# Score products and output projection as pairs of 64-row tiles

### Which function is being tuned?

```python
def attention(x):                       # x: 16 x 512 x 128, normalised
    q, k, v = (x @ w.T + b for w, b in ((wq_w, wq_b), (wk_w, wk_b), (wv_w, wv_b)))
    q, k, v = (split_heads(t, 2, 64) for t in (q, k, v))       # b h s d
    logits = einsum('bhik,bhjk->bhij', q, k) / 8.0
    A = softmax(logits, axis=-1)
    preout = merge_heads(einsum('bhij,bhjd->bhid', A, v))
    return preout @ wo_w.T + wo_b

x = x + attention(layernorm(x))
u = fp4(layernorm(x))
h = silu(u @ fp4(w_gate).T) * (u @ fp4(w_up).T)
x = x + fp4(h) @ fp4(w_down).T
```

### Which lines change?

The zero-padded copies of q and of the projection weights are gone. q of both heads lies in one tile qT, and a score product reads 64 rows of it and of kT: head 0 in rows 0 to 63 into ps_score0, head 1 in rows 64 to 127 into ps_score1, one behind the other. Slot s now means query block s // 2 and head s % 2. Both products of a pair are issued at one place, after both exponentials of the pair before; the orders of VectorE and ScalarE stay as they were. The output projection of a token block becomes two 64-row products, each head into its own bank (before, one product with 256 columns). Small parts of the diff (memsets, set-up waits) are left out.

```diff
@@ -106,7 +105,7 @@
         x_norm = sb("x_norm", [P, T, D])
         x_normT = sb("x_normT", [P, S])
 
-        q_head = [sb(f"q_head{h}", [P, S]) for h in range(H)]
+        qT = sb("qT", [P, S])
         kT = sb("kT", [P, S])
         v = sb("v", [P, T, D])
         neg_max = sb("neg_max", [P, SLOTS])
...
@@ -211,6 +210,11 @@
 
             return T * b + t + 1
 
+        def column(s):
+
+            qt, h = divmod(s, H)
+            return h * T + qt
+
         def blocks(ap):
             return ap.rearrange("p (b k) -> p b k", k=FP4_BLOCK)
 
...
@@ -417,11 +418,8 @@
             def copy_q(b):
 
                 wait(act, q_psum, b + 1)
-                for h in range(H):
-                    rows = slice(h * DH, (h + 1) * DH)
-                    ins = act.activation(q_head[h][rows, :], ps_q[rows, :], ACT.Identity,
-                                         bias=bq_scaled[rows, :], scale=LOGIT_SCALE)
-                ins.then_inc(q_done, 1)
+                act.activation(qT[:, :], ps_q[:, :], ACT.Identity, bias=bq_scaled[:, :],
+                               scale=LOGIT_SCALE).then_inc(q_done, 1)
 
             def copy_k(b):
                 wait(act, k_psum, b + 1)
...
@@ -443,6 +441,7 @@
                                ACT.Copy).then_inc(ffn_weights_done, 1)
 
             def exponential(b, s):
+                c = column(s)
                 if isinstance(b, int) and b == 1 and s == 0:
                     copy_ffn_weights()
                 wait(act, max_done[s], b + 1)
...
@@ -450,11 +449,11 @@
                     wait(act, probsT_psum[s - 2], b + 1)
                 else:
                     wait(act, probsT_psum[SLOTS - 2 + s], b)
-                act.activation(probs[s % 2][:, :], ps_score[s % 2][:, :], ACT.Exp, bias=neg_max[:, s:s + 1],
-                               accum_out=row_sum[:, s:s + 1]).then_inc(probs_done[s], 1)
+                act.activation(probs[s % 2][:, :], ps_score[s % 2][:, :], ACT.Exp, bias=neg_max[:, c:c + 1],
+                               accum_out=row_sum[:, c:c + 1]).then_inc(probs_done[s], 1)
 
             def copy_probsT(b, s):
-                h, qt = divmod(s, T)
+                qt, h = divmod(s, H)
                 wait(act, probsT_psum[s], b + 1)
                 act.activation(probsT[:, h, :, qt * P:(qt + 1) * P],
                                ps_probsT[s % 2][:, :].rearrange("p (k q) -> p k q", k=T),
...
@@ -610,7 +604,8 @@
 
             def row_max(b, s):
                 wait(dve, score_psum[s], b + 1)
-                dve.tensor_reduce(neg_max[:, s:s + 1], ps_score[s % 2][:, :], AX.X, ALU.max,
+                c = column(s)
+                dve.tensor_reduce(neg_max[:, c:c + 1], ps_score[s % 2][:, :], AX.X, ALU.max,
                                   negate=True).then_inc(max_done[s], 1)
                 if isinstance(b, int) and b == 0 and s < 6:
                     round_ffn_weights(s)
...
@@ -623,19 +618,17 @@
             def add_head0(b):
                 wait(dve, inv_sum_done, b + 1)
                 wait(dve, x_bias_done, b + 1)
+                wait(dve, proj_psum[0], b + 1)
                 for t in range(T):
-                    if t % 2 == 0:
-                        wait(dve, proj_psum[t // 2], b + 1)
-                    c = (t % 2) * H * D
-                    ins = dve.scalar_tensor_tensor(x_half[:, t, :], ps_proj[t // 2][:, c:c + D], inv_sum[:, t:t + 1],
+                    ins = dve.scalar_tensor_tensor(x_half[:, t, :], ps_proj[0][:, t * D:(t + 1) * D], inv_sum[:, t:t + 1],
                                                    x_bias[:, t, :], ALU.mult, ALU.add)
                 ins.then_inc(proj_head0, 1)
 
             def add_head1(b):
                 wait(dve, proj_head0, b + 1)
+                wait(dve, proj_psum[1], b + 1)
                 for t in range(T):
-                    c = (t % 2) * H * D + D
-                    ins = dve.scalar_tensor_tensor(x_mid[:, t, :], ps_proj[t // 2][:, c:c + D], inv_sum[:, T + t:T + t + 1],
+                    ins = dve.scalar_tensor_tensor(x_mid[:, t, :], ps_proj[1][:, t * D:(t + 1) * D], inv_sum[:, T + t:T + t + 1],
                                                    x_half[:, t, :], ALU.mult, ALU.add)
                 ins.then_inc(x_mid_done, 1)
 
...
@@ -899,17 +892,19 @@
                                     start=True, stop=True)
                 ins.then_inc(v_psum, 1)
 
-            def scores(b, s):
-                h, qt = divmod(s, T)
-                if isinstance(b, int) and b == 1 and s == 0:
+            def scores(b, qt):
+
+                if isinstance(b, int) and b == 1 and qt == 0:
                     transpose_ffn_weights()
-                if isinstance(b, int) and b == 0 and s == 1:
+                if isinstance(b, int) and b == 0 and qt == 0:
                     pe.wait_ge(out_bias_done, 1)
-                if s == 0:
+                if qt == 0:
                     wait(pe, q_done, b + 1)
                     wait(pe, k_done, b + 1)
-                pe.matmul(ps_score[s % 2][:, :], q_head[h][:, qt * P:(qt + 1) * P], kT[:, :],
-                          start=True, stop=True).then_inc(score_psum[s], 1)
+                for h in range(H):
+                    rows = slice(h * DH, (h + 1) * DH)
+                    pe.matmul(ps_score[h][:, :], qT[rows, qt * P:(qt + 1) * P], kT[rows, :],
+                              start=True, stop=True).then_inc(score_psum[H * qt + h], 1)
 
             def transpose_probs(b, s):
                 wait(pe, probs_done[s], b + 1)
...
@@ -928,14 +923,16 @@
                 if k == T - 1:
                     ins.then_inc(attn_psum, 1)
 
-            def project_out(b, half):
+            def project_out(b):
 
                 wait(pe, attn_done, b + 1)
-                for t in (2 * half, 2 * half + 1):
-                    c = (t % 2) * H * D
-                    ins = pe.matmul(ps_proj[half][:, c:c + H * D], attnT[:, t * P:(t + 1) * P],
-                                    wo_heads[:, :, :].rearrange("p h d -> p (h d)"), start=True, stop=True)
-                ins.then_inc(proj_psum[half], 1)
+                for t in range(T):
+                    for h in range(H):
+                        rows = slice(h * DH, (h + 1) * DH)
+                        ins = pe.matmul(ps_proj[h][:, t * D:(t + 1) * D], attnT[rows, t * P:(t + 1) * P],
+                                        woT[rows, :], start=True, stop=True)
+                        if t == T - 1:
+                            ins.then_inc(proj_psum[h], 1)
 
             def transpose_u(b):
                 wait(pe, u_fp4_done, b + 1)
...
@@ -980,9 +977,7 @@
                 if has(1):
                     if has(2):
                         wait(pe, gated_done, nth(n - 2, 2))
-                    project_out(n - 1, 0)
-                    wait(pe, attn_done, n)
-                    project_out(n - 1, 1)
+                    project_out(n - 1)
                 if has(0):
                     wait(pe, x_normT_done, n + 1)
                     project_k(n)
...
@@ -1002,10 +997,8 @@
                 if has(0):
                     if has(1):
                         wait(pe, probs_done[6], n)
+                        wait(pe, probs_done[7], n)
                     scores(n, 0)
-                    if has(1):
-                        wait(pe, probs_done[7], n)
-                    scores(n, 1)
                 if has(2):
                     if has(0):
                         wait(pe, v_done, n + 1)
...
@@ -1024,12 +1017,11 @@
                     transpose_hidden(n - 2, 1)
                 if has(0):
                     wait(pe, probs_done[0], n + 1)
-                    scores(n, 2)
+                    wait(pe, probs_done[1], n + 1)
+                    scores(n, 1)
                     if has(1):
                         wait(pe, probsT_done[6], n)
                     transpose_probs(n, 0)
-                    wait(pe, probs_done[1], n + 1)
-                    scores(n, 3)
                     if has(1):
                         wait(pe, probsT_done[7], n)
                     transpose_probs(n, 1)
...
@@ -1038,26 +1030,24 @@
                     down_product(n - 2, 0)
                 if has(0):
                     wait(pe, probs_done[2], n + 1)
-                    scores(n, 4)
+                    wait(pe, probs_done[3], n + 1)
+                    scores(n, 2)
                     wait(pe, probsT_done[0], n + 1)
                     transpose_probs(n, 2)
                 if has(2):
                     down_product(n - 2, 1)
                 if has(0):
-                    wait(pe, probs_done[3], n + 1)
-                    scores(n, 5)
                     wait(pe, probsT_done[1], n + 1)
                     transpose_probs(n, 3)
                     wait(pe, probs_done[4], n + 1)
-                    scores(n, 6)
+                    wait(pe, probs_done[5], n + 1)
+                    scores(n, 3)
                     wait(pe, probsT_done[2], n + 1)
```

(13 more changed lines are left out.)

### Where does the old version spend its time?

One profiled execution on the slowest core, in us unless ns is written; L12 is line 12 of the kernel. 1 busy time (PEld: TensorE's weight loads), 2 busy tenths in 40 slices (PEclk: granted clock), 3 DMA queues, 4 the chain that ended last, 5 costly groups with the idle time before them and its releaser, 6 DMA issues.

```text
span 544.9 us, 8485 instructions
## 1 busy us (share of the span) xinstructions
PE 498.0 (91%) x2321; PEld 298.0 (55%) x2321; DVE 449.3 (82%) x1265; ACT 295.0 (54%) x710; POOL 377.1 (69%) x477
## 2 busy tenths in 40 slices
PE   3978999999999999999999999999999999998575
PEld 2444465565556565565565565565555566564444
DVE  4636798888979898888979898898979888888875
ACT  1545656574646556474656566474656567472121
POOL 5023587787878777787878777787878777885450
PEclk9989999999999999999999999999999999999676
DMA  3000000100000010100000010100000010000000
GB/s 93 4 0 22 0 21 2 38 1 21 19 19 19 0 38 0 38 0 19 19 19 19 0 38 0 38 0 19 19 19 19 0 38 0 19 0 19 0 20 20
DMA packets 18863, 9.34 MB, mean 17 GB/s; under 512 B 1122, under 2 KB 18851, under 8 KB 18851
## 3 DMA queue, kind: packets, MB, share of 16 engines
q1 hardware_dynamic: 18850, 9.20, 5.9%
HBM read 5.00 MB, written 4.19 MB: 17 GB/s over the span
## 4 chain that ended last, share of the span: by engine, by line
PE 40%; DVE 32%; POOL 15%; issue 10%; ACT 2%; SPq 1%; DMA 0%; POOLq 0%; DVEq 0%; ACTq 0%
PE ps_a L926 11%; DVE neg_max L613 6%; PE ps_gate L949 5%; PE ps_up L952 5%; POOL u L314 5%; PE ps_b L963 4%; PE ps_score L911 4%; PE ps_probsT L917 4%; DVE x_half L630 3%; DVE u_m L690 3%; DVE u_m L695 3%; POOL rstd L305 3%; DVE hid_scale L728 2%; POOL hid_v L361 2%; POOL hid_v L346 2%
## 5 line engine op out<-in xcount | busy, mean ns | idle before, releaser
L911 PE MATMUL ps_score<-kT,q_head 128*128 128x512 f32 x256 | 133.8, 614 | 15.5 <-ACT probs L453 13.2
L453 ACT ACTIVATE probs<-ps_score,neg_max 128x512 f32<-128x512 f32 x128 | 88.0, 688 | 84.8 <-DVE neg_max L613 84.7
L917 PEld LDWEIGHTS ps_probsT<-ident,probs 128*128 128x128 f32 x512 | 62.3, 141 | 59.7 <-issue 43.5
L613 DVE TENSOR_REDUCE neg_max<-ps_score 128x1 f32<-128x512 f32 x128 | 84.1, 667 | 10.5 <-PE ps_score L911 10.3
L917 PE MATMUL ps_probsT<-ident,probs 128*128 128x128 f32 x512 | 77.2, 273 | 1.7 <-ACT probs L453 1.7
L354 POOL TENSOR_TENSOR hid_v<-hid_v,hid_m 128x352 f32<-128x352 f32 x62 | 57.6, 928 | 27.3 <-DVE hid_m L747 27.3
L459 ACT ACTIVATE probsT<-ps_probsT 128x512 f32<-128x512 f32 x128 | 73.9, 594 | 0.4 <-PE ps_probsT L917 0.3
L346 POOL TENSOR_TENSOR hid_v<-hid,hid_inv 128x352 f32<-128x352 f32 x62 | 48.6, 784 | 32.6 <-DVE hid_inv L733 32.6
L479 ACT ACTIVATE tanh_g<-ps_gate 128x352 f32<-128x352 f32 x64 | 29.6, 462 | 74.5 <-PE ps_gate L949 74.3
L926 PE MATMUL ps_a<-probsT,v 128*64 128x512 f32 x256 | 63.5, 619 | 0.8 <-ACT probsT L459 0.8
L911 PEld LDWEIGHTS ps_score<-kT,q_head 128*128 128x128 f32 x256 | 40.7, 189 | 39.3 <-ACT probs L453 27.3
(11 more groups left out here) (121 smaller groups left out, 893.3 us busy)
## 6 DMA issues: line engine op xcount, KB each, us to landing
x_in<-in_x SPq DMA_DIRECT2D x16, 256.0 KB, 2.8
out_x<-y SPq DMA_DIRECT2D x16, 256.0 KB, 2.3
fw<-in_w_down SPq DMA_DIRECT2D x1, 176.0 KB, 2.4
fw<-in_w_gate SPq DMA_DIRECT2D x2, 64.0 KB, 1.8
fw<-in_w_up SPq DMA_DIRECT2D x2, 64.0 KB, 2.0
w_raw<-in_wq_w SPq DMA_DIRECT2D x1, 64.0 KB
w_raw<-in_wk_w SPq DMA_DIRECT2D x1, 64.0 KB
w_raw<-in_wv_w SPq DMA_DIRECT2D x1, 64.0 KB
```

The source lines that it names most:

```text
L453: act.activation(probs[s % 2][:, :], ps_score[s % 2][:, :], ACT.Exp, bias=neg_max[:, s:s + 1], accum_out=row_sum[:, s:s + 1]).then_inc(pro ...
L613: dve.tensor_reduce(neg_max[:, s:s + 1], ps_score[s % 2][:, :], AX.X, ALU.max, negate=True).then_inc(max_done[s], 1)
L911: pe.matmul(ps_score[s % 2][:, :], q_head[h][:, qt * P:(qt + 1) * P], kT[:, :], start=True, stop=True).then_inc(score_psum[s], 1)
L917: ins = pe.transpose(ps_probsT[s % 2][:, k * P:(k + 1) * P], probs[s % 2][:, k * P:(k + 1) * P], ident[:, :])
```

### What were the times without the change?

| what | value |
|---|---|
| median of 3 runs | 547.67 us (546.92 to 547.67) |
| span of the profiled execution | 544.9 us |
| TensorE (PE) busy | 498.0 us, 91% |
| VectorE (DVE) busy | 449.3 us, 82% |
| ScalarE (ACT) busy | 295.0 us, 54% |
| GpSimd (POOL) busy | 377.1 us, 69% |
| chain that ended last | PE 40%, DVE 32%, POOL 15%, issue 10%, ACT 2% |

### What was expected?

It took the ring of scores, maxima and exponentials as the bound, with VectorE and ScalarE pacing TensorE; 39 to 45 us lost over 13 loop steps, plus a few us in the first three, gave 590 us, range 563 to 606.

### Faster or slower?

Change in run time: +10.8%.

The changed kernel takes 606.5 us (median of 4 runs, 604.0 to 608.5) against 547.67 us before (median of 4, 546.9 to 547.9). The ratio is 1.108, with a 95% interval of 1.105 to 1.111. The direction was forecast; the time lies 0.5 us above the range.

The account below looks back on a forecast made before the run.

Parts of the forecast that it names:

- Less TensorE work, about 4 us per step: Score products on TensorE: overlapping row halves make a pair cost about 1.0 us, removing some 4 us per 30.8 us step.
- The projection, at most 0.8 us per step and off the path: Output projection on TensorE: may save up to 0.8 us more per step, but VectorE only reads it later.
- The wait in the ring: Scores, maxima, exponentials over two PSUM banks: pairs wait for both exponentials before; VectorE stands about 2.2 us, 3 to 3.5 per step.
- few us: First three steps, outside the 13 loop steps: a loss of a few us, counted besides the loop's.
- the freed TensorE time lies in waits: From maximum 6 to the last transpose of probabilities: both engines tight, so TensorE's saved time does not shorten the step.
- the loop's 42 us: The 13 loop steps: 3 to 3.5 us lost in each, counted as 39 to 45 us.
- The way to the other side: Slack behind the last exponential absorbs delays, half of TensorE's 4 us per step counts: about 520 us; any speedup over 0.2%: 0.11.

### Why the prediction had the direction and the place of the wait right and the time too low

**The main cause.** The changed kernel took 606.5 us against 547.67 us because the score products are issued in pairs: each pair, and all that stands behind it in TensorE's order, waits for both exponentials of the pair before it, while VectorE and ScalarE keep their fixed orders. With this pairing on 128-row tiles, at the clock of the kernel before, the kernel took 597.8 us; with single products on the same tiles, and the order of query blocks and heads and the projection as in the change, it took 546.5 us. The pairing is the difference, 51 us. On 64-row tiles the pairing costs 38.9 us with the clock held up (585.66 us with products whose results are overwritten put into TensorE's gaps), and the low clock that it brings with it 20.8 us more.

**Less TensorE work, about 4 us per step: right, and worth little.** The prediction took from the overlap of the attention product that two 64-row products take about 1.0 us. The pair took 1.13 us. The score products of all 16 batches fell from 133.8 to 84.8 us busy, part of them at half clock, and to 72.3 us with the clock held up, which is 3.8 us per batch. The Trainium skill, "TensorE: Matmul & The Clock Gate", section "The mechanism", says that products in different row groups of the array run at the same time; the trace agrees, with four passes in 1.13 us where two passes on all rows also took 1.13. At full clock the overlap does count for something: pairs took 585.7 us with half rows and filled gaps, and 597.8 us with all rows. Without the filling the half rows were the slower ones, 606.5 us.

**The projection, at most 0.8 us per step and off the path: right.** With the new projection alone TensorE was busy for 490.2 us instead of 498.0, about 0.5 us per step, and the kernel took 545.63 us, ratio 0.999 (0.996 to 1.002).

**The wait in the ring: right in place, too large in size.** The prediction said that the maximum of score product 4 (of the eight of a batch, numbered 0 to 7) comes 2.2 us later in a step, that of product 5 also 2.2 us and that of product 6 3.5 us, and counted 3 to 3.5 us per step. Measured from the last attention product of the batch before, they came 2.3, 1.3 and 3.2 us later. With the products put into the gaps, which held the clock at 1.00 in the loop, they came 2.3, 1.3 and 2.6 us later, and a step took 33.13 us against 30.75, 2.4 us more. Maximum 5 was less late than forecast, and at full clock maximum 6 with it, because two VectorE operations ahead of maximum 5 got faster (0.42 and 0.43 us instead of 0.99 and 0.89). In the changed kernel part of this was lost again: exponential 5 waited for TensorE, whose transposes of probabilities 3 had to free its buffer and took 1.06 us at half clock, and started at 270.99 instead of right behind the maximum at 270.5. So the pairing cost 31 us in the 13 loop steps, where 39 to 45 were forecast, and 6.5 us before the first mark (the last attention product of the third batch), more than the "few us" forecast for the first steps.

**The step that failed: the sum had no term for TensorE's clock.** It priced every TensorE row at the 1.00 of the old profile's loop, and that "the freed TensorE time lies in waits" cost nothing. In the changed kernel, stretches with TensorE busy for 2.8 of 5 us were followed by stretches at 0.50, in which a score pair takes 2.08 us instead of 1.13 and four transposes 1.1 us instead of 0.6. Holding the clock up took the time from 606.5 to 585.66 us, so the low clock cost 20.8 us: in the profiles 15.5 us in the loop (34.32 against 33.13 us, times 13), 7.3 us in the first steps and about 1 in the last, which makes 24 between the two profiled executions. The Trainium skill, "TensorE: Matmul & The Clock Gate", section "HAM oscillation — how this bites in real kernels", says that waits between groups of products let the clock fall, so that the next group starts slow. The trace agrees by the windows with 1.00 and then 0.51 and 0.50; but the waits that the page describes are DMA waits of about 3 to 5 us, and here TensorE had stood for no more than 2.48 us when the clock fell at about 230 us.

**Where luck came in.** The loop lost 46.4 us, close to the 39 to 45 forecast, but as 31 us of pairing and 15.5 us of low clock: the wait was priced too high and the clock at nothing. Ahead of the first mark, where "a few us" stood, 13.8 us were lost, 6.5 by the pairing and 7.3 by the clock. The 590 us are the kernel before and the loop's 42 us; the few us of the first steps are not in them.

**The way to the other side, slack that absorbs the delays (520 us): did not come.** VectorE's idle time before the maxima grew from 10.5 to 87.3 us, and nothing behind the last exponential took it up: from the last mark to the end the two profiles need 47.7 and 48.1 us.

**What stays open.** The pairing joins a wait with a place in TensorE's order. With the pairs in their place but head 0's product waiting only for its own bank, the kernel took 579.4 us. There maximum 4 came back to its old place in the step, but exponential 4 still came 1.6 us late, because the transposes that free its buffer stand behind the pair's second product. How much of the other half of the loss is this order and how much the clock was not told apart.

### What carries over to other kernels?

Where two buffers form a ring through three engines, issuing both buffers' work as one group means that neither is refilled before both are free, and that all work behind the group waits too: before making it, write down for each consumer in the ring when its next input can be there, under the orders of the engines as they stand. Time taken off TensorE in such a ring is not just without value, it can cost (pairs took 597.8 us on all rows and 606.5 us, with less TensorE work, on half rows): look at how busy TensorE stays in the thinnest stretch of a step, since it may be slowed in the next one. Filling the gaps with products whose results are overwritten is a cheap test of how much of a loss is clock.

### What did the runs show of the hardware that was not expected?

- Two 64-row float32 products into two banks overlap nearly fully: 1.13 us for the pair, 1.12 us for one alone. A single product on 64 rows is not faster than on 128 rows (1.13 us).
- The granted clock can go from 1.00 to 0.50 inside one step and back, about once a step. Half rows with single products cost 13.6 us (560.1 against 546.5 us). In the profiles most of this lies ahead of the loop (9.5 of 11.6 us), where one stretch of some 17 us from about 50 us on was at half clock; the loop ran at 1.00 in both.
- VectorE's bit mask and rounding operations (`tensor_scalar`) on 128x512 SBUF tiles took 992 and 894 ns (medians) in the kernel before, where GpSimd worked at the same time, and 417 and 427 ns in the changed one, where GpSimd stood waiting for VectorE (2.23 us idle ahead of its next operation on this tile). It does not go with the changed code: with the change's code but head 0's product waiting only for its own bank, GpSimd worked at the same time again, and the first of the two took 993 ns (median). The delay of 2.3 us at maximum 4 gave back 1.0 us in this way.
